# Gated cross-attention with a ternary feed-forward part: the whole feed-forward part behind the last maximum, a new order of the first two batches, and roots and offsets half a step apart

## The chip, the cores and the metric

The kernel runs on one core of a Trainium2 chip. The metric is device time in microseconds (us) of one execution. The engines in the profile are PE (TensorE), PEld (its weight loads), DVE (VectorE), ACT (ScalarE), POOL (GpSimd) and SP (SyncE, which issues most transfers). Each engine works through its own list in order, and semaphores order the lists among themselves.

## The reference

```python
# x: (16, 128, 256), ctx: (16, 128, 64)
def xattn(q, k, v):                 # 32 query heads, 8 key heads, 8 features each, G = 4
    scores = einsum('bkgsd,bktd->bkgst', qh, kh) / sqrt(8)
    return einsum('bkgst,bktd->bkgsd', softmax(scores), vh)    # k = v = ctx
def ffn(x):                         # 256 -> 1024 -> 256
    hidden = relu(einsum('bsd,hd->bsh', x, sign(up_weight)) * up_scale)
    return einsum('bsh,dh->bsd', hidden, sign(down_weight)) * down_scale * output_scale
x = x + tanh(g_xattn) * xattn(layernorm(x), ctx, ctx)
return x + tanh(g_ffn) * ffn(layernorm(x))
```

## The kernel before

The tokens stay in SBUF (`X`), and the order of each engine's work is written out by hand in a loop over steps t, each with eight blocks c, one for each key head.

**Attention.** A batch b goes through a pipeline of several steps. GpSimd normalises its queries (`layer_norm`, L328), makes the high half (`high_queries`, L341) and the low half (`low_queries`, L316); transposing transfers on SP's queue bring them into `QT` (`stacked`, L226). Batches 0 and 1 are transposed on TensorE instead (`stack`, L926), with the normalisation and the high halves on ScalarE. TensorE computes the scores of a head (`scores`, L948) and VectorE its negated row maximum (`maxima`, L766); `scores(u)` waits for `maxima(u - 4)`, since it writes the same quarter of PSUM. There are 128 maxima, eight for each batch, and in step t VectorE makes those of batch t + 1 (from its fourth on) and the first of batch t + 2. For each half of a batch, GpSimd scales and splits the maxima (`shift_halves`, L361 to L366), TensorE transposes them (`shift_back`, L997), VectorE copies them out (`shift_out`, L773) and a transfer puts them into rows of `QT` (`shifts`, L240). In step t TensorE then computes batch t's transposed and shifted scores (`shifted`, L962), ScalarE its exponentials (L592), TensorE its sums (`sums`, L976), ScalarE a copy (L596), TensorE the way back (`queries_back`, L984), VectorE the division (`normalise`, L780 and L784), and GpSimd adds the result to `X` (`add_attention`, L350).

**First layer norm.** VectorE takes statistics (L658) and aggregates four batches at a time (`aggregates`, L664, and `VE1`, L666); GpSimd raises to the power of -0.5 (`inverse_roots`, L311); VectorE makes the offsets from it (`offsets`, L672). `inverse_roots(3)` and `(4)` stand at the end of GpSimd's list of steps 3 and 7, `offsets(3)` and `(4)` right behind the first maximum of steps 4 and 8.

**Feed-forward part.** It works on four groups of four batches, and on eight blocks of 128 hidden units in each: 32 blocks g. A group is prepared by statistics (`norm_batch`, L706; `aggregate_group`, L713 and L715), a root on GpSimd (`root_group`, L373), `offsets_group` (L721), `apply_batch` on ScalarE (L499), the high and the low half (`high_group`, `low_group`: on GpSimd for group 0, on VectorE at L728 and L734 for the others), and two transposing transfers (`tokens`, L258). For a block, TensorE multiplies by the signs of the up weights (`up`, L1021, four matmuls), ScalarE forms the hidden values in single precision (`HF`, L554) and their high half (`HP`, L563), VectorE the low half (`hidden_low`, L738), and TensorE multiplies by the signs of the down weights (`down`, L1038, eight matmuls). In blocks 0 to 5, VectorE makes `HF` itself (`first_low`, L745). After each group VectorE scales and adds the outputs (L753, L761) and SP stores them.

**Where the two overlap.** Group 0 is prepared during steps 7 to 12, and `up(0)` to `up(6)` and `down(0)` to `down(4)` stand between the blocks of steps 14 and 15. Step 16 holds the rest of group 0 and the last `normalise`. Groups 1 to 3 follow in a loop in which TensorE's list is `up(g)`, `down(g - 2)`.

Of the kernel before, what the change touches and what calls it, by code (L numbers as in the profile page):

```python
# [19 lines left out]
def flamingo_kernel(nc: bass.Bass, x, ctx_in, g_xattn, g_ffn, up_w, down_w, up_s, down_s, out_s, out):  # L20
# [5 lines left out]
    D = 8  # L26
# [17 lines left out]
    with es:  # L44
# [6 lines left out]
        def sem(name):  # L51
# [57 lines left out]
        NA1 = sb("NA1", [128, B], fp32)  # L109
        VR1 = sb("VR1", [128, B], fp32)  # L110
        JK = sb("JK", [128, E], fp32)
# [13 lines left out]
        PXh = PX[:, :].bitcast(fp16)  # L125
# [23 lines left out]
        mean_ready, var_ready, nb2_ready = sem("mean_ready"), sem("var_ready"), sem("nb2_ready")  # L149
# [7 lines left out]
        q_ready, hi_ready, lo_ready = sem("q_ready"), sem("hi_ready"), sem("lo_ready")  # L157
# [8 lines left out]
        sign_done, ut_ld, dt_ld = (sem(n) for n in ("sign_done", "ut_ld", "dt_ld"))  # L166
# [5 lines left out]
        up_done, hf_ready, hfd_ready, hh_ready, hl_ready, down_done, y_done = (  # L172
            sem(n) for n in ("up_done", "hf_ready", "hfd_ready", "hh_ready", "hl_ready", "down_done", "y_done"))
# [17 lines left out]
        def up_bank(g):  # L191

            return g % 2 if g < 8 else (g - 6) % 4
# [7 lines left out]
        def _(sp):  # L201
# [17 lines left out]
            def stacked(b, r):  # L219

                sp.wait_ge(lo_ready, b + 2)
# [20 lines left out]
            def up_signs(h):  # L242

                sp.wait_ge(sign_done, 4)
                sp.dma_start_transpose(UT[:, 4 * h:4 * h + 4, :, :].rearrange("p k c n -> p (k c) n"),
                                       SU[:, 4 * h:4 * h + 4, :].rearrange("p k f -> p (k f)")).then_inc(ut_ld, 16)
# [14 lines left out]
            for t in range(-1, B + 1):  # L261
# [38 lines left out]
        def _(pool):  # L300
# [13 lines left out]
            def low_queries(b, rows):  # L314

                nc.gpsimd.tensor_tensor(  # L316
# [6 lines left out]
            def layer_norm(b, n):  # L323

                pool.wait_ge(nb_ready, n + 1)
                pool.wait_ge(lo_ready, halves_of(b - 2))
# [48 lines left out]
            def high_group(n):  # L375

                pool.wait_ge(xn_ready, GB * n + GB)
                nc.gpsimd.tensor_copy(XH[:, 0, :, :], XN[:, :, :]).then_inc(xh_ready, 1)

            def low_group(n):  # L380

                pool.wait_ge(xh_ready, n + 1)
                nc.gpsimd.tensor_tensor(XH[:, 1, :, :], XN[:, :, :], XH[:, 0, :, :], ALU.subtract).then_inc(xl_ready, 1)

# [22 lines left out]
            nc.gpsimd.memset(va[1][:, :, :, 0:16], 0.0).then_inc(v_ready, 1)  # L407
            rest_of_keys()
            inverse_roots(1)
            nc.gpsimd.memset(va[1][:, :, :, 17 + D:32], 0.0).then_inc(v_ready, 1)  # L410
            low_keys()
            pool.wait_ge(hi_ready, halves_of(1))
            low_queries(1, slice(0, QH))

            for t in range(-1, B + 1):
                if t == 0:
                    inverse_roots(2)
                if has(t, 1):
                    shift_halves(t + 1, 0)
                if t == -1:  # L420
                    pool.wait_ge(hi_ready, halves_of(2))
                    low_queries(2, slice(0, QH))
                    shift_halves(0, 1)
                if has(t, 4):
                    layer_norm(t + 4, 1 if t + 4 < GB else (t + 4) // GB + 1)
                    high_queries(t + 4)
                if t >= 0 and has(t, 1):
                    shift_halves(t + 1, 1)
                if has(t, -2):
                    add_attention(t - 2)  # L430
                if has(t, 4):
                    pool.wait_ge(hi_ready, halves_of(t + 4))
                    low_queries(t + 4, slice(0, QH))
# [7 lines left out]
                if t == B - 2:  # L441
                    root_group(1)

            add_attention(B - 1)
            root_group(2)
# [4 lines left out]
        def _(act):  # L450
# [31 lines left out]
            def statistics(b):  # L482

                act.wait_ge(ld_x[b // GB + 1], 16)
                if b > GB:
                    act.wait_ge(var_ready, b - GB)
                nc.scalar.activation(JK[:, :], X[:, b, :], ACT.Identity, scale=-1.0 / (16 * E),
                                     accum_out=NA1[:, b:b + 1]).then_inc(mean_ready, 1)
                act.wait_ge(mean_ready, b - GB + 1)
# [632 lines left out]
```

## Time and profile before

| what | before |
|---|---|
| median of 3 runs (lowest, highest) | 209.68 us (209.29, 212.36) |
| the profiled execution, its own time | 211.87 us |
| its span, first to last instruction | 210.1 us |
| busy, share of the span: PE, DVE, ACT, POOL | 82%, 76%, 66%, 49% |
| mean granted TensorE clock | 0.899 of full |

The times of rows and the shares are those of the one profiled execution. Full clock of TensorE is 2.4 GHz and its lower level 1.2 GHz. A matmul's busy time is modelled, so starts of consecutive blocks say more than the ends. An engine's idle time counts only where something on the way to the end waits for that engine.

### The profile page before, as it was taken

What the parts mean: (1) busy time and instruction counts of PE and PEld (TensorE: products, weight loads), DVE (VectorE), ACT (ScalarE), POOL (GpSimd) and SP (SyncE); (2) the same over time, 40 slices, a digit from 0 to 9 for tenths busy, and PEclk for the clock granted to TensorE, in tenths of its full rate; (3) what the DMA queues carried; (4) which work ended last, traced back from release to release, by engine and by line L of the source; (5) the groups of instructions that cost most, each with busy time, mean ns of one, the idle gap of its engine ahead of it and who ended that gap; (6) DMA issues with size and microseconds to landing.
All of it is one profiled execution on the core that took longest, in us unless ns stands there. A gap on an engine that the chain in (4) does not pass through costs nothing.

```text
span 210.1 us, 4191 instructions
## 1 busy us (share of the span) xinstructions
PE 173.1 (82%) x1441; PEld 94.3 (45%) x1441; DVE 160.3 (76%) x356; ACT 139.1 (66%) x247; POOL 102.8 (49%) x209
## 2 busy tenths in 40 slices
PE   3837699599598897987999976989959899999990
PEld 3616345344334443442444431244525566566660
DVE  7595997969699996898999991685482794955644
ACT  2976156568568788366898773578634869877650
POOL 5696976748967898497885940311013002000000
PEclk9985557979969999699999995799996999999998
DMA  5995547838846954228395864200040051080302
GB/s 109 259 355 206 101 62 144 96 63 153 105 90 116 129 107 76 53 58 103 63 95 103 81 139 91 40 15 3 0 100 3 0 145 55 3 170 29 101 3 100
DMA packets 59061, 19.55 MB, mean 93 GB/s; under 512 B 53536, under 2 KB 58784, under 8 KB 59040
## 3 DMA queue, kind: packets, MB, share of 16 engines
q1 hardware_dynamic: 57280, 19.01, 46.2%
q10 hardware_dynamic: 1760, 0.27, 0.9%
q8 instruction: 12, 0.20, 0.4%
q14 instruction: 9, 0.07, 0.1%
HBM read 4.86 MB, written 2.10 MB: 33 GB/s over the span
## 4 chain that ended last, share of the span: by engine, by line
PE 40%; DVE 21%; POOL 12%; ACT 11%; issue 6%; DMA 6%; SPq 2%; ACTq 0%; POOLq 0%; DVEq 0%
PE PO L976 9%; DVE NM L766 7%; PE PSA L1021 5%; PE PT L962 5%; DMA QT<-MT 4%; POOL QS L316 3%; PE PT L1038 3%; DVE HP L738 3%; PE PSB L1038 3%; PE PX L984 3%; ACT HP L563 3%; PE PSA L948 3%; ACT HF L554 3%; PE PSB L948 2%; ACT P L592 2%
## 5 line engine op out<-in xcount | busy, mean ns | idle before, releaser
L592 ACT ACTIVATE P<-PT 128x512 f32<-128x512 f32 x128 | 70.4, 596 | 33.4 <-PE PT L962 31.8
L962 PE MATMUL PT<-QT,KTA 64*128 64x512 f16 x128 | 45.1, 416 | 9.5 <-DMA QT<-MT 4.2
L766 DVE TENSOR_REDUCE NM<-PSA 128x4 f32<-128x512 f32 x64 | 43.0, 672 | 0.0
L766 DVE TENSOR_REDUCE NM<-PSB 128x4 f32<-128x512 f32 x64 | 41.0, 671 | 0.3 <-PE PSB L948 0.2
L976 PE MATMUL PO<-P,VA 128*32 128x512 f32 x256 | 38.4, 674 | 0.8 <-ACT OS L596 0.6
L738 DVE TENSOR_TENSOR HP<-HF,HP 128x512 f16<-128x512 f32 x32 | 22.0, 690 | 19.1 <-ACT HP L563 18.9
L948 PE MATMUL PSA<-KTA,QT 64*128 64x128 bf16 x256 | 26.4, 232 | 6.0 <-DVE NM L766 5.8
L948 PE MATMUL PSB<-KTA,QT 64*128 64x128 bf16 x256 | 27.3, 235 | 2.0 <-DVE NM L766 1.9
L962 PEld LDWEIGHTS PT<-QT,KTA 64*128 64x128 bf16 x128 | 12.1, 97 | 37.3 <-ACT P L592 15.3
L316 POOL TENSOR_TENSOR QS<-Q,QS 128x768 f16<-128x768 f32 (+1 forms) x17 | 27.2, 1603 | 2.0 <-ACT QS L530 1.9
L1021 PE MATMUL PSA<-XT,UT 128*128 128x512 f16 x80 | 22.0, 400 | 1.8 <-DMA UT<-SU 1.8
L350 POOL TENSOR_TENSOR X<-X,AO 128x128 f32<-128x128 f32 x32 | 13.9, 456 | 17.6 <-DVE AO L784 17.6
L361 POOL TENSOR_SCALAR MS<-NM 128x16 f32<-128x16 f32 x32 | 8.6, 268 | 25.4 <-PE PX L997 23.8
L948 PEld LDWEIGHTS PSA<-KTA,QT 64*128 64x128 f16 x256 | 16.0, 99 | 9.1 <-issue 7.3
L948 PEld LDWEIGHTS PSB<-KTA,QT 64*128 64x128 f16 x256 | 17.0, 100 | 4.7 <-DVE NM L766 4.5
L1038 PE MATMUL PSB<-DT,HP 128*128 128x256 f16 x128 | 17.4, 281 | 0.5 <-DVE HP L738 0.5
L1038 PE MATMUL PT<-DT,HP 128*128 128x256 f16 x128 | 16.4, 273 | 1.3 <-DVE HP L738 1.1
L1038 PEld LDWEIGHTS PSB<-DT,HP 128*128 128x128 f16 x128 | 12.4, 101 | 6.2 <-issue 1.7
L1038 PEld LDWEIGHTS PT<-DT,HP 128*128 128x128 f16 x128 | 12.3, 98 | 6.5 <-DVE HP L738 2.5
L596 ACT COPY OS<-PO 128x512 f32<-128x512 f32 x16 | 9.4, 585 | 7.9 <-PE PO L976 7.8
L984 PE MATMUL PX<-IDF,OS 128*128 128x128 f32 x64 | 11.0, 296 | 3.3 <-DVE AO L784 2.6
L373 POOL TENSOR_TENSOR RS<-VE,HALF 128x4 f32<-128x4 f32 x4 | 4.5, 1120 | 17.1 <-DVE VE L715 17.1
(104 smaller groups left out, 253.7 us busy)
## 6 DMA issues: line engine op xcount, KB each, us to landing
out<-X SPq DMA_DIRECT2D x8, 256.0 KB, 2.3
X<-in_x SPq DMA_DIRECT2D x3, 512.0 KB, 10.6
UW<-in_L_ffn_up_weight SPq DMA_DIRECT2D x1, 1024.0 KB, 10.1
DW<-in_L_ffn_down_weight SPq DMA_DIRECT2D x1, 1024.0 KB, 9.9
QT<-MT SPq DMA_DIRECT2D x32, 8.0 KB
QT<-QS SPq DMA_TRANSPOSE x28, 3.1
CTX<-in_ctx SPq DMA_DIRECT2D x1, 384.0 KB, 5.6
X<-in_x SPq DMA_DIRECT2D x1, 384.0 KB, 6.8
```

Source lines behind the costliest of these rows:

```text
L316: nc.gpsimd.tensor_tensor(QS[b % 2][:, rows, 1, 0:ONE].rearrange("p h (r d) -> p h r d", d=D), Q[b % 2][:, rows, :].rearrange("p h (o d) - ...
L350: last = nc.gpsimd.tensor_tensor(xs, xs, AO[b % 2][:, :, :, s, :].rearrange("p g c d -> p c g d"), ALU.add)
L592: nc.scalar.activation(P[t % 2][:, c, :], PT_[c % 2][:, :], ACT.Exp, scale=SCALE).then_inc(exp_done, 1)
L596: nc.scalar.copy(OS[(t - 1) % 2][:, :], PO[:, :]).then_inc(os_ready, 1)
L738: nc.vector.tensor_tensor(HP[g % 4][:, 1, :], HF[g % 2][:, :], HP[g % 4][:, 0, :], ALU.subtract).then_inc(hl_ready, 1)
L766: nc.vector.tensor_reduce(NM[b % 2][:, c // 4, c % 2, c // 2 % 2, :], PSU[u % 4].rearrange("p (g t) -> p g t", g=G), AX.X, ALU.max, negate ...
L948: last = nc.tensor.matmul(PSU[u % 4][:, g * 128:(g + 1) * 128], QT[b % 4][rows, c // 2, g * 128:(g + 1) * 128], KTA[rows, b, c // 2 * 128: ...
L962: nc.tensor.matmul(PT_[c % 2][:, :], KTA[rows, b, c // 2 * 128:c // 2 * 128 + 128], QT[b % 4][rows, c // 2, :], start=True, stop=True).the ...
L976: last = nc.tensor.matmul(PO[32 * c:32 * c + 32, :], VA[:, b, j * 32:j * 32 + 32], P[b % 2][:, j, :], start=hf == 0, stop=hf == 1)
L984: last = nc.tensor.transpose(PX[:, g * 128:(g + 1) * 128], OS[b % 2][:, g * 128:(g + 1) * 128], IDF[:, :])
L1021: last = nc.tensor.matmul(UB[up_bank(g)], UT[:, k, c, :], XT[n % 2][:, p, :, c, :], start=(p == 0 and c == 0), stop=(p == 1 and c == FC - 1))
L1038: last = nc.tensor.matmul(YB[n % 2][i // 2][:, i % 2 * E:i % 2 * E + E], HP[g % 4][:, p, i * 128:(i + 1) * 128], DT[:, :, k, :], start=(k ...
```

## The change

All 32 blocks of the feed-forward part now come behind the last maximum, which stands in block 4 of step 14. Step 16 is gone. Group 0 and group 1 are prepared by VectorE alone, in steps 14 and 15, with `apply_batch` as a tensor_scalar there (only the roots stay on GpSimd); groups 2 and 3 are prepared as before, at other blocks. All blocks take the same way through ScalarE, and `up` goes round four banks throughout. In the first two batches the low halves of the queries move from GpSimd to VectorE, the first shift goes ahead of batch 1's transposition, and ScalarE normalises ahead of `middle` and `keys_out(1)`. `VE1`, `VE2` and `UN` are made by scalar_tensor_tensor in place of tensor_scalar. The roots 3 and 4 move to the middle of GpSimd's steps 2 and 6, the offsets to block 4 of steps 3 and 7. The transfers of keys from batch 6 on are issued one step later, and those of the signs about one step earlier.

```diff
 # SP
+            for t in range(-1, B):
...
                 if t == B - 3:
-                    up_signs(0)
-                    tokens(0, 0)
+                    up_signs(1)
                 if t == B - 2:
-                    up_signs(1)
-                    down_signs(0)
+                    down_signs(1)
...
+                if t == B - 4:
+                    up_signs(0)
                 if t == B - 3:
-                    tokens(0, 1)
-                if t == B - 2:
-                    down_signs(1)
-                if 0 <= t <= 5:
-                    keys(t + 2)
+                    down_signs(0)
+                if t in (0, 2, 3, 4, 5, 6):
+                    keys(2 if t == 0 else t + 1)
-            for p in range(2):
-                tokens(1, p)
+            for n in range(2):
+                for p in range(2):
+                    tokens(n, p)
 # GpSimd
             inverse_roots(0)
-            for r in range(2):
-                pool.wait_ge(hi_ready, r + 1)
-                low_queries(0, slice(16 * r, 16 * r + 16))
...
+            inverse_roots(1)
             rest_of_keys()
-            inverse_roots(1)
...
+            shift_halves(0, 0)
+            low_queries(2)
             low_keys()
-            pool.wait_ge(hi_ready, halves_of(1))
-            low_queries(1, slice(0, QH))
+            shift_halves(0, 1)
...
+                if t == B - 2:
+                    root_group(0)
                 if has(t, 4):
                     layer_norm(t + 4, 1 if t + 4 < GB else (t + 4) // GB + 1)
                     high_queries(t + 4)
+                if t in (2, 6):
+                    inverse_roots(3 + t // 6)
                 if t >= 0 and has(t, 1):
                     shift_halves(t + 1, 1)
+                if t == B - 1:
+                    root_group(1)
...
-                if t in (3, 7):
-                    inverse_roots(3 + t // 7)
-                if t == B - 7:
-                    root_group(0)
-                if t == B - 4:
-                    high_group(0)
-                    low_group(0)
 # ScalarE
+            hidden(0)
+            act.wait_ge(pv_done, 2 * B)
+            nc.scalar.copy(OS[(B - 1) % 2][:, :], PO[:, :]).then_inc(os_ready, 1)
+            for g in range(1, NG * HK):
+                hidden(g)
+                if g in (3, 4):
+                    apply_batch(2, 2 * (g - 3))
+                    apply_batch(2, 2 * (g - 3) + 1)
...
 # VectorE
-                nc.vector.tensor_scalar(VE1[:, STAT[n]], MV1[:, STAT[n], 1], EPS, None, ALU.add).then_inc(ve_ready, 1)
+                nc.vector.scalar_tensor_tensor(VE1[:, STAT[n]], MV1[:, STAT[n], 1], EPS, MV1[:, STAT[n], 1], ALU.add,
+                                               ALU.max).then_inc(ve_ready, 1)
...
+            def apply_batch(n, i):
+                b = n * GB + i
...
+                nc.vector.tensor_scalar(XN[:, i, :], X[:, b, :], RS2[:, b:b + 1], NB2[:, b:b + 1], ALU.mult,
+                                        ALU.add).then_inc(xn_ready, 1)
...
+            for r in range(2):
+                low_queries(0, slice(16 * r, 16 * r + 16), r + 1)
...
+                            low_queries(1, slice(0, QH), halves_of(1))
+                            shift_out(0, 0)
...
-                    if (t, c) == (4, 0):
-                        offsets(3)
-                    if (t, c) == (8, 0):
-                        offsets(4)
+                    if (t, c) in ((3, 4), (7, 4)):
+                        offsets(3 + t // 7)
...
+                    if t == B - 2 and c == 5:
+                        norm_batch(0)
+                        norm_batch(1)
+                    if t == B - 2 and c == 6:
+                        norm_batch(2)
+                        norm_batch(3)
                         aggregate_group(0)
+                    if t == B - 2 and c == 7:
+                        output_factors()
+                        for b in range(GB, GB + 2):
+                            norm_batch(b)
                         offsets_group(0)
+                        for i in range(GB):
+                            apply_batch(0, i)
+                    if t == B - 1:
+                        if c == 1:
+                            high_group(0)
+                            low_group(0)
+                        if c == 2:
+                            for b in range(GB + 2, 2 * GB):
+                                norm_batch(b)
+                            aggregate_group(1)
+                        if c == 5:
+                            for b in range(2 * GB, 3 * GB):
+                                norm_batch(b)
+                            aggregate_group(2)
+                            offsets_group(1)
+                            for i in range(GB):
+                                apply_batch(1, i)
+                        if c == 7:
+                            high_group(1)
+                            low_group(1)
+            hidden_low(0)
+            normalise(B - 2)
+            hidden_low(1)
+            normalise(B - 1)
 # TensorE
                     if t == -1 and c == 0:
+                        shift_back(0, 0)
                         stack(1, 0, QBANK1[0])
...
-                    if t == B - 2 and c in (1, 3, 5, 7):
-                        up(c // 2)
-                    if t == B - 1:
-                        if c in (1, 3, 5):
-                            up(4 + c // 2)
-                        if c in (0, 2, 4, 6, 7):
-                            down({0: 0, 2: 1, 4: 2, 6: 3, 7: 4}[c])
...
+                    if (t, c) == (B - 1, 6):
+                        up(0)
+                    if (t, c) == (B - 1, 7):
+                        pe.wait_ge(ao_ready, B - 2)
+                        queries_back(B - 2)
+            up(1)
+            sums(B - 1, 1)
+            down(0)
+            pe.wait_ge(ao_ready, B - 1)
+            queries_back(B - 1)
+            up(2)
+            down(1)
+            up(3)
+            for g in range(4, NG * HK + 2):
                 if g < NG * HK:
                     up(g)
                 down(g - 2)
```

## Rows read from the trace of the kernel before

**Rows 1.** The page, part 2: busy tenths and granted clock in 40 slices of 5.25 us.
```profile
PE   3837699599598897987999976989959899999990
DVE  7595997969699996898999991685482794955644
PEclk9985557979969999699999995799996999999998
```

**Rows 2.** Stretches of four steps: length, busy us of PE, PEld, DVE, ACT, POOL, clock, DMA.
```profile
54.49:63.86 9.37, 7.26 (x63) 3.26 (x63) 7.65 (x18) 5.44 (x10) 6.92 (x16) 0.82 0.55 108
82.66:91.91 9.25, 7.38 (x63) 3.34 (x63) 7.50 (x20) 4.93 (x10) 6.25 (x13) 0.82 0.37 71
99.74:105.82 6.08, 5.69 (x63) 2.88 (x63) 5.72 (x14) 5.33 (x10) 5.54 (x13) 1.00 0.42 82
105.82:111.87 6.05, 5.45 (x63) 2.96 (x64) 6.01 (x14) 5.69 (x12) 5.50 (x13) 1.00 0.83 88
```

**Rows 3.** The waits (total us, times, longest); then the timeline around roots (start, us).
```profile
DVE NB L672 <- POOL RS L311: 4.1, 2, 2.1
...
54.60 1.04 POOL L311 TENSOR_TENSOR RS<-VE,HALF 128x4 f32<-128x4 f32 x1
...
88.66 0.21 DVE L773 COPY MT<-PX 32x128 f16<-32x128 f16 x1 [0.73 <-PE PX L997]
...
100.11 0.16 DVE L721 SCALAR_TENSOR_TENSOR NB<-MV,RS 128x4 f32<-128x4 f32 x1 [0.32 <-POOL RS L373]
```

**Rows 4.** Timeline of VectorE and GpSimd at the start, and the last maximum.
```profile
6.95 1.77 POOL L316 TENSOR_TENSOR QS<-Q,QS 128x384 f16<-128x384 f32 x2 [1.73 <-ACT QS L530]
...
10.50 0.74 DVE L666 TENSOR_SCALAR VE<-MV 128x3 f32<-128x3 f32 x1
...
18.05 0.69 DVE L826 COPY QT<-PT 128x1024 f16<-128x1024 f16 x1 [1.43 <-PE PT L926]
...
23.55 1.64 POOL L316 TENSOR_TENSOR QS<-Q,QS 128x768 f16<-128x768 f32 x1
23.70 1.51 DVE L666 TENSOR_SCALAR VE<-MV 128x4 f32<-128x4 f32 x1
...
125.42 0.69 DVE L766 TENSOR_REDUCE NM<-PSB 128x4 f32<-128x512 f32 x1 [0.21 <-PE PSB L948]
```

**Rows 5.** VectorE's groups by line (busy us, mean ns, idle before), and one group's statistics.
```profile
L738 DVE TENSOR_TENSOR HP<-HF,HP 128x512 f16<-128x512 f32 x32 | 22.0, 690 | 19.1 <-ACT HP L563 18.9
L784 DVE TENSOR_TENSOR AO<-PX,RC 128x256 f32<-128x256 f32 x16 | 6.8, 425 | 0.6
L780 DVE RECIPROCAL RC<-PX 128x32 f32<-128x32 f32 x16 | 5.5, 344 | 1.5 <-PE PX L984 1.5
L734 DVE TENSOR_TENSOR XH<-XN,XH 128x1024 f16<-128x1024 f32 x3 | 3.7, 1221 | 0.0
...
154.12 1.40 DVE L706 BATCH_NORM_STATS2 ST<-X 128x6 f32<-128x256 f32 x4
155.55 0.38 DVE L713 BATCH_NORM_AGGREGATE MV<-ST 128x2 f32<-128x6 f32 x4
```

**Rows 6.** Landing of the token transposes (page, part 6); then TensorE's timeline behind step 13.
```profile
XT<-XH SPq DMA_TRANSPOSE x8, 2.9
...
125.48 0.66 PE L984 MATMUL PX<-IDF,OS 128*128 128x128 f32 x4
...
157.47 1.91 PE L1021 MATMUL PO<-XT,UT 128*128 128x512 f16 x4
160.82 1.03 PE L1021 MATMUL PX<-XT,UT 128*128 128x512 f16 x4
162.55 1.03 PE L1021 MATMUL PSA<-XT,UT 128*128 128x512 f16 x4
164.29 1.03 PE L1021 MATMUL PSA<-XT,UT 128*128 128x512 f16 x4
...
201.00 1.03 PE L1021 MATMUL PSA<-XT,UT 128*128 128x512 f16 x4
```

More of the change, by code:

```diff
@@ L124, in flamingo_kernel @@
         PX = pb("PX", [128, 512], fp32)
-        PXh = PX[:, :].bitcast(fp16)
+        MBANK = [b[:, :].bitcast(fp16) for b in (PO, PX)]
         PSP = [PSA, PSB]
@@ L165, in flamingo_kernel @@
         rc_ready, ao_ready, x1_ready = sem("rc_ready"), sem("ao_ready"), sem("x1_ready")
-        sign_done, ut_ld, dt_ld = (sem(n) for n in ("sign_done", "ut_ld", "dt_ld"))
+        sign_done, dt_ld = sem("sign_done"), sem("dt_ld")
+        ut_ld = [sem(f"ut_ld{i}") for i in range(2)]
         um_ready, umt_done, uma_ready, umb_done, us_step, un_ready, cs_ready = (
@@ L191, in up_bank, with shift_bank @@
         def up_bank(g):
-            return g % 2 if g < 8 else (g - 6) % 4
+            return g % 4
+        def shift_bank(b):
+            return MBANK[0][0:32, 768:896] if b == 0 else MBANK[1][0:32, 0:128]
         def halves_of(b):
@@ L312, in inverse_roots, with low_queries @@
                                         ALU.pow).then_inc(rs_ready, 1)
-            def low_queries(b, rows):
+            def low_queries(b):
+                rows = slice(0, QH)
+                pool.wait_ge(hi_ready, halves_of(b))
                 nc.gpsimd.tensor_tensor(
@@ L576, in _ @@
                            QBANK[1][:, 0:1024]).then_inc(qt_ready[1], 1)
-            middle()
             layer_norm(1, 1)
             high_queries(1, slice(0, QH))
-            keys_out(1)
             layer_norm(2, 1)
             high_queries(2, slice(0, QH))
+            middle()
+            keys_out(1)
             stacked_out(1)
             values()
-            for t in range(B + 1):
+            for t in range(B):
                 for c in range(NC):
-                    if has(t, 0):
-                        act.wait_ge(t_done, NC * t + c + 1)
-                        if t >= 2 and c % 4 == 0:
-                            act.wait_ge(pv_done, 2 * (t - 2) + c // 4 + 1)
-                        nc.scalar.activation(P[t % 2][:, c, :], PT_[c % 2][:, :], ACT.Exp,
-                                             scale=SCALE).then_inc(exp_done, 1)
+                    act.wait_ge(t_done, NC * t + c + 1)
+                    if t >= 2 and c % 4 == 0:
+                        act.wait_ge(pv_done, 2 * (t - 2) + c // 4 + 1)
+                    nc.scalar.activation(P[t % 2][:, c, :], PT_[c % 2][:, :], ACT.Exp,
+                                         scale=SCALE).then_inc(exp_done, 1)
                     if c == 3 and has(t, -1):
@@ L653, in low_twice, with low_queries @@
                 nc.vector.tensor_copy(KP[:, ks, 1, :], KP[:, ks, 0, :]).then_inc(k_twice, 1)
+            def low_queries(b, rows, done):
+                dve.wait_ge(hi_ready, done)
+                nc.vector.tensor_tensor(
+                    QS[b % 2][:, rows, 1, 0:ONE].rearrange("p h (r d) -> p h r d", d=D),
+                    Q[b % 2][:, rows, :].rearrange("p h (o d) -> p h o d", o=1).to_broadcast(
+                        [128, rows.stop - rows.start, 3, D]),
+                    QS[b % 2][:, rows, 0, 0:ONE].rearrange("p h (r d) -> p h r d", d=D),
+                    ALU.subtract).then_inc(lo_first, 1)
             def statistics(b, n):
@@ L802, in _ @@
             aggregates(1)
-            for t in range(-2, B + 1):
+            for t in range(-2, B):
                 for c in range(NC):
@@ L863, in _ @@
-                    if t == B - 1 and c == 7:
-                        hidden_low(6)
-                    if t == B and c == 0:
-                        high_group(1)
-                        low_group(1)
-                    if t == B and c == 2:
-                        hidden_low(7)
-                        for b in range(2 * GB, 3 * GB):
-                            norm_batch(b)
-                        aggregate_group(2)
-                    if t == B and c == 6:
-                        normalise(B - 1)
+                        for i in range(GB):
+                            apply_batch(0, i)
@@ L876, in _ @@
+            hidden_low(0)
+            normalise(B - 2)
+            hidden_low(1)
+            normalise(B - 1)
             dve.wait_ge(cs_ready, 1)
-            for g in range(HK, NG * HK):
+            for g in range(2, NG * HK):
                 hidden_low(g)
                 n, k = g // HK, g % HK
+                if g == 2:
+                    offsets_group(2)
                 if k == 1:
@@ L1052, in _ @@
             pe.wait_ge(k_out[0], 1)
-            for t in range(-2, B + 1):
+            for t in range(-2, B):
                 for c in range(NC):
@@ L1075, in _ @@
                             sums(t - 1, 1)
-                        if has(t, 1):
+                        if t >= 0 and has(t, 1):
                             shift_back(t + 1, 0)
```

232 lines of the change are left out of this document (83 added, 149 removed).

## The prediction

> **What bounds the kernel now.** I first read the page's slices [rows 1]: until 125 us VectorE is at 9 tenths or near it in most slices, and after 157 us TensorE is (page, part 1: 82% of the span against VectorE's 76%). So the span has a front, set by VectorE's 128 maxima, a middle in which neither engine is full, and a back set by TensorE. Next I cut the front into steps t, from one batch's first exponential to the next's, with the view by stretches [rows 2]. Two steps that nothing disturbs take 6.08 and 6.05 us, with VectorE busy 5.72 and 6.01, TensorE 5.69 and 5.45, GpSimd 5.54 and 5.50. That is a floor which three engines share. Steps 4 and 8 take 9.37 and 9.25 with hardly more work in them, so 3.3 and 3.2 us in them are waiting. The waits say for what [rows 3]: VectorE's `offsets` (L672) waited twice for GpSimd's `pow` (L311), 4.1 us together. In the program, `inverse_roots(3)` and `(4)` end GpSimd's list of steps 3 and 7, behind `low_queries`, while VectorE asks for them as the first thing of steps 4 and 8. Nothing on VectorE can pass the waiting instruction, so all its maxima queue behind it, and behind them the scores, the exponentials and the sums.
>
> The last maximum ends at 125.42 + 0.69 = 126.1 us, which I call M [rows 4]. From M to the end are 84.0 us. In the undisturbed back, a hidden block (its `up` and its `down`, half each) takes 1.74 us at full clock, and 38.45 / 21 = 1.83 us with the short waits at each group's turn, from the start of up(10) at 162.55 to that of up(31) at 201.00. From there to the end are 9.1 us [rows 6].
>
> **The front, part by part.**
> - *Start.* `low_queries` of batches 0 and 1 moves from GpSimd to VectorE. GpSimd's two halves took 1.77 [rows 4]. On VectorE I interpolate between 512 elements in 0.69 and 1024 in 1.22 [rows 5]: 0.56 for a half, 0.96 for the whole of batch 1. The first half gains 0.3, the second stands ahead of the copy of the queries and costs 0.2. `VE` becomes a scalar_tensor_tensor: 0.74 and 1.51 [rows 4] against 0.16 for the same form in L721 [rows 3], −0.6 and −1.35. The 1.43 that VectorE waited for batch 1's transposes [rows 4] goes, since they depended on GpSimd's `low_queries(1)`; in its place VectorE has that 0.96 itself, and I allow 0.2 for new waits around the first shift, which now stands ahead of them on TensorE. Sum: −0.3 + 0.2 − 0.6 − 1.35 − 1.45 + 0.95 + 0.2 = −2.3.
> - *Roots and offsets.* The roots go behind `high_queries` in steps 2 and 6, the offsets to block 4 of steps 3 and 7. That leaves more than half a step, about 4 us, for a `pow` of 1.04 [rows 3]. The waits go: −4.1. Behind the waiting `pow` GpSimd now holds the second half's shift, but its last maximum comes about as late, so I take nothing for it. The clock fell in both steps, to a mean of 0.82 [rows 2], and a shift came late afterwards (0.73 at 88.66 [rows 3]); of the excess of 3.3 and 3.2, beyond the 2.0 each, I count 1.2 in all.
> - *Work moved behind M.* Four statistics (1.40), their aggregation (0.38 and 0.16, 0.55 [rows 5, 3]), the offset (0.16) with its wait (0.32 [rows 3]) and `output_factors` (four small dependent instructions, the widest over 256 elements, which took 0.42 in L784 [rows 5]; I take 1.0) leave VectorE's front: −3.4. ScalarE's and GpSimd's share of the group 0 preparation leaves too; neither set the pace, so nothing.
> - *Keys one step later.* Their transposes share a queue with the shifts; batch 2i needs them several steps on. Nothing either way.
>
> M comes at 126.1 − 2.3 − 4.1 − 1.2 − 3.4 = 115.1.
>
> The `VE` term is where a rule and the trace can part. The row: `VE` took 1.51 beside a GpSimd operation that began 0.15 earlier and ended almost with it [rows 4]. The Trainium skill, SBUF — State Buffer, Who interferes with whom, says that VectorE and GpSimd share a port pair under an exclusive lock, and that a VectorE instruction with two SBUF inputs contends with a GpSimd one that reads SBUF. The new form has two such inputs, so by that rule it could wait as before and M would be 1.9 later; the row agrees for the old form, and no row here shows the new one beside GpSimd.
>
> **The back, part by part.** Group 0 no longer runs inside steps 14 and 15; all 32 blocks follow M. What stands between M and the first `hidden_low` on VectorE, in its own order: two `normalise` (2 × 0.77), twelve statistics (3 × 1.40), three aggregations (3 × 0.55), two offsets (0.3), factors (1.0), two shifts (0.4), two high halves (2 × 0.69), two low halves (2 × 1.22) [rows 5] (a high half, a cast of 1024 elements to half precision, I take as the 0.69 of L738), and eight `apply_batch`, new on VectorE. For these the ends are 0.16 [rows 3] and 1.51 (if each waits as `VE` did); GpSimd has little left there, so I take 0.42, L784's time for the same 256 elements [rows 5]: 3.4. Sum: 1.5 + 4.2 + 1.65 + 0.3 + 1.0 + 0.4 + 1.4 + 2.45 + 3.4 = 16.3.
>
> Its inputs are there in time. Group 0's halves end at about M + 8.8, its transposes land 2.9 later [rows 6], so up(0) starts at about M + 11.7. The last exponentials, two of which queue behind up(0) or its neighbour on TensorE, end near M + 14, ScalarE's first hidden block near M + 15. So VectorE is last: `hidden_low(0)` runs until M + 17.0, down(0) starts at M + 17.1. Then TensorE does, in order, down(0), the return of the last queries, up(2), down(1), up(3): 4 × 0.87 + 0.66 = 4.1 [rows 6], and up(4) starts at M + 21.2. The other 27 starts at 1.83 bring up(31) to M + 70.6, and 9.1 more the end: M + 79.7.
>
> TensorE is thinly used from M to M + 17, and in the kernel before the granted clock fell at both such places, for about one and a half slices from 126 us and part of one at 157 us [rows 1]. At the lower level (1.2 GHz) a block takes 160.82 − 157.47 = 3.35 [rows 6] instead of 1.74, 1.6 more. I take 2.0, between 0 (all hidden behind VectorE's 16.3) and 5 (three blocks exposed). The back: 81.7, against 84.0.
>
> **Sum.** 115.1 + 81.7 = 196.8 us of span. The profiled execution took 211.87 for a span of 210.1, so 198.6 for one like it; it was 2.2 above the median of 209.68, and I expect 196.5 as the median. The measurement of this kernel can tell about 2% from no change.
>
> **The rivals.**
> - *The shared floor holds the front.* GpSimd needs 5.5 of each 6.05 [rows 2]; with the `pow` in mid-step its shifts come late and TensorE's queue, in order, holds the scores. Then half of the front's 11.0 is lost: 202. For it: three engines within 0.5 of each other. Against it: in steps 10 and 11 no such wait is seen. 0.15.
> - *The hand-over is long.* The eight applies wait for GpSimd, 1.1 more each, and three blocks run at 1.2 GHz: +9 + 3 = 208, no change that could be told. For it: `VE`. Against: GpSimd does only four roots, four additions and one shift in that stretch. 0.08.
> - *The lower clock lasts, and the kernel is slower.* The feed-forward part was half covered by the attention; now each block is bare, so each one at 1.2 GHz costs 1.6. Eight in a row eat the gain (13.2 / 1.6), eleven make it slower by 2%; twelve give 215.8. For it: the clock did stay low through three whole slices from 16 to 31 us [rows 1]. Against: there TensorE kept waiting, and at 126 and 157 us it rose again once the blocks ran back to back. 0.04. The Trainium skill, TensorE: Matmul & The Clock Gate, HAM oscillation, warns of just such waits, which throttle the clock again and again; the trace agrees on the falls, and every fall behind 40 us ended.
> - *More than counted.* The clock holds throughout and the residual waits of the front, some 4 us, go with the stalls: 191. 0.13.
>
> **How the numbers follow.** My forecast has 0.60, with its own range of 193 to 200.5 (1.9 for `VE`, 2 down and 3 up for the clock, 1 to 2 for the applies). The range wanted reaches over the first rival and to the last: 190.5 to 204. Faster by over 2% means under 205.5: 0.60 + 0.15 + 0.13 = 0.88; within 2%: 0.08; slower: 0.04.
>
> **What would show it.** VectorE's wait for the root gone, and steps 4 and 8 near 6.5; `VE` short; the first maximum near 10.4 and the last ending near 115; up(0) some 12 us and up(4) some 21 us behind it, with `hidden_low(0)` released by VectorE's own queue; 1.83 per block from then on. It would be wrong if M fell by under 7 us, if GpSimd or the shifts appeared as VectorE's releaser in steps 2 to 9, or if the clock stayed at the lower level for more than three blocks.

## The result and the profile after

| | before | after |
|---|---|---|
| median (lowest, highest) beside each other | 211.02 us (209.29, 212.87) | 200.18 us (199.24, 201.94) |
| ratio, 95% interval | | 0.9501 [0.9403, 0.96] |
| the profiled execution, its span | 211.87, 210.1 us | 199.24, 197.4 us |
| mean granted TensorE clock | 0.899 | 0.938 |

The ratios and their intervals are formed from the faster executions alone, those within some 1.5% of the fastest of their kernel, and the medians from all: the kernel before took 206 to 213 us from one execution to another, and its traced one, 211.87, is among the longer.

The change is 4 to 5% faster (run again as e0 and e15 below: 0.954 and 0.9594): 200.18 against a forecast of 196.5, inside the range of 190.5 to 204. The sum of the span came out at 197.4 for a forecast of 196.8, but not by the steps that were put down. The start missed by 5.2 us in one direction, the front and the back by 1.9 and 2.7 in the other; that they nearly cancelled is luck.

The page after, part 2 (40 slices, here of 4.9 us), to be held against [rows 1]:

```profile
PE   3757869868979899888898886898999799999990
DVE  7797899799999999999999989997477865646544
PEclk9996555899999999999999999699999999999999
```

VectorE is now at 9 tenths in nearly every slice from 39 to 133 us. The two dents in TensorE's clock around 59 and 88 us are gone, and behind 40 us only one slice, from 123 to 128 us, falls to 0.6.

Three stretches show where the time went: start (to the first exponential), front (from there to the end of the last maximum, M), back. The view by stretches: length, busy us of PE, PEld, DVE, ACT, POOL, granted clock, DMA share, GB/s. First before:

```profile
0.00:24.51 24.51, 15.05 (x128) 10.86 (x128) 18.87 (x51) 13.34 (x21) 18.01 (x30) 0.78 0.71 209
24.51:126.11 101.60, 85.90 (x861) 42.87 (x861) 91.00 (x206) 73.83 (x138) 76.80 (x166) 0.90 0.63 98
126.11:210.10 83.99, 72.19 (x453) 40.55 (x452) 50.43 (x101) 51.94 (x89) 7.96 (x14) 0.93 0.22 54
```

and after:

```profile
0.00:27.37 27.37, 17.27 (x130) 13.01 (x131) 22.71 (x51) 13.21 (x21) 15.78 (x27) 0.79 0.69 198
27.37:118.41 91.04, 79.62 (x863) 40.88 (x861) 87.19 (x197) 72.83 (x135) 71.95 (x162) 0.95 0.61 105
118.41:197.40 78.99, 68.10 (x452) 39.82 (x450) 53.79 (x119) 52.76 (x89) 9.08 (x15) 0.97 0.25 58
```

The start is 2.9 us *longer*, the front 10.6 shorter, the back 5.0 shorter. VectorE's work in the start rose by 3.8 us (18.87 to 22.71). The low halves of the queries, which it now makes itself, are 2.0 of that (1.02 and 0.96 in L621). A cast and an offset that take longer, shown in the next section, are another 2.5, and `VE` takes less.

Steps 4, 8, 10 and 11 after, the same view as [rows 2]:

```profile
55.61:62.15 6.54, 5.54 (x63) 2.79 (x63) 6.50 (x14) 5.38 (x10) 5.45 (x13) 1.00 0.75 146
80.70:86.61 5.91, 5.30 (x63) 2.69 (x61) 5.67 (x13) 5.35 (x11) 5.36 (x13) 1.00 0.47 90
92.61:98.54 5.93, 5.32 (x63) 2.79 (x63) 5.78 (x14) 4.83 (x10) 5.38 (x13) 1.00 0.47 91
98.54:104.50 5.96, 5.35 (x63) 2.82 (x63) 5.80 (x13) 4.83 (x9) 5.41 (x13) 1.00 0.53 80
```

Steps 4 and 8 fell from 9.37 and 9.25 to 6.54 and 5.91, the clock in them from 0.82 to 1.00, and steps 10 and 11 are a little below their 6.08 and 6.05. The wait for the root [rows 3] no longer stands among VectorE's waits.

### The profile page after: what moved, and what is told of

It is laid out like the page before. It is cut to its first block, busy times and chain, and to the rows that moved or that the text cites. A ratio compares the mean times of both kernels' runs of the same rounds, so it can differ in the third digit from the quotient of the medians.

```text
span 197.4 us, 4175 instructions
## 1 busy us (share of the span) xinstructions
PE 165.0 (84%) x1441; PEld 93.7 (47%) x1441; DVE 163.7 (83%) x364; ACT 138.8 (70%) x245; POOL 96.8 (49%) x204
## 4 chain that ended last, share of the span: by engine, by line
PE 37%; DVE 28%; issue 11%; DMA 7%; POOL 6%; ACT 6%; SPq 2%; POOLq 1%; ACTq 0%
PE PO L967 9%; DVE NM L743 8%; DMA QT<-MT 7%; PE PT L953 5%; PE PT L1024 4%; PE PSA L1007 4%; PE PX L975 3%; DVE X L738 3%; DVE YS L730 3%; DVE HP L724 2%; ACT P L561 2%; PE PSB L1024 2%; PE PSB L939 2%; PE PSA L939 2%; DVE ST L631 2%
## 5 line engine op out<-in xcount | busy, mean ns | idle before, releaser
L953 PE MATMUL PT<-QT,KTA 64*128 64x512 f16 x128 | 43.3, 407 | 9.0 <-DMA QT<-MT 4.6
L967 PE MATMUL PO<-P,VA 128*32 128x512 f32 x256 | 35.8, 632 | 2.6 <-ACT OS L565 2.4
L939 PE MATMUL PSB<-KTA,QT 64*128 64x128 bf16 x256 | 26.8, 233 | 1.6 <-DVE NM L743 1.6
L320 POOL TENSOR_TENSOR QS<-Q,QS 128x768 f16<-128x768 f32 x14 | 23.5, 1681 | 0.1
L939 PEld LDWEIGHTS PSA<-KTA,QT 64*128 64x128 f16 x256 | 16.3, 99 | 6.3 <-issue 3.2
L1024 PE MATMUL PSB<-DT,HP 128*128 128x256 f16 x128 | 16.6, 273 | 1.0 <-DVE HP L724 0.9
L1007 PE MATMUL PSA<-XT,UT 128*128 128x512 f16 x64 | 16.4, 379 | 0.0
L524 ACT ACTIVATE HF<-PSA,UN 128x512 f32<-128x512 f32 x16 | 11.0, 686 | 5.6 <-PE PSA L1007 4.4
L565 ACT COPY OS<-PO 128x512 f32<-128x512 f32 x15 | 8.8, 586 | 4.1 <-PE PO L967 4.1
```

The source lines that it names most:

```text
L320: nc.gpsimd.tensor_tensor(QS[b % 2][:, rows, 1, 0:ONE].rearrange("p h (r d) -> p h r d", d=D), Q[b % 2][:, rows, :].rearrange("p h (o d) - ...
L524: nc.scalar.activation(HF[g % 2][:, :], UB[up_bank(g)], ACT.Relu, scale=UN[:, k:k + 1]).then_inc(hf_ready, 1)
L939: last = nc.tensor.matmul(PSU[u % 4][:, g * 128:(g + 1) * 128], QT[b % 4][rows, c // 2, g * 128:(g + 1) * 128], KTA[rows, b, c // 2 * 128: ...
L953: nc.tensor.matmul(PT_[c % 2][:, :], KTA[rows, b, c // 2 * 128:c // 2 * 128 + 128], QT[b % 4][rows, c // 2, :], start=True, stop=True).the ...
L967: last = nc.tensor.matmul(PO[32 * c:32 * c + 32, :], VA[:, b, j * 32:j * 32 + 32], P[b % 2][:, j, :], start=hf == 0, stop=hf == 1)
L1007: last = nc.tensor.matmul(UB[up_bank(g)], UT[:, k, c, :], XT[n % 2][:, p, :, c, :], start=(p == 0 and c == 0), stop=(p == 1 and c == FC - 1))
```

## Why the start became longer

Timeline of the start after (start, us, engine, line, operation, idle before):

```profile
5.24 0.95 POOL L401 MEMSET VA<- 128x1024 f32 x1
5.40 1.34 DVE L772 CAST KP<-KR 128x256 bf16<-128x256 f32 x1
6.12 0.47 POOL L402 MEMSET VA<- 128x448 f32 x1
...
11.57 0.16 DVE L639 SCALAR_TENSOR_TENSOR VE<-MV 128x3 f32<-128x3 f32 x1
...
12.71 1.64 POOL L386 TENSOR_TENSOR KR<-CTX,KP 128x768 f32<-128x768 f32 x1
12.78 1.58 DVE L646 SCALAR_TENSOR_TENSOR NB<-MV,RS 128x3 f32<-128x3 f32 x1
...
16.17 0.96 DVE L621 TENSOR_TENSOR QS<-Q,QS 128x768 f16<-128x768 f32 x1
16.25 1.00 POOL L368 TENSOR_SCALAR MS<-NM 128x16 f32<-128x16 f32 x1 [1.90 <-DVE NM L743]
...
18.20 0.21 DVE L750 COPY MT<-PO 32x128 f16<-32x128 f16 x1 [1.07 <-PE PO L986]
```

Three of these operations had their own price before, in rows of its timeline that no argument ahead of the result used:

```profile
5.33 0.29 DVE L795 CAST KP<-KR 128x256 bf16<-128x256 f32 x1
...
12.42 0.15 DVE L672 SCALAR_TENSOR_TENSOR NB<-MV,RS 128x3 f32<-128x3 f32 x1
...
17.00 0.26 POOL L361 TENSOR_SCALAR MS<-NM 128x16 f32<-128x16 f32 x1
```

So an operation beside one of the other engine, VectorE with GpSimd or the reverse, was held three times: the cast of the keys behind two memsets, which ran from 5.24 to 6.59 (+1.05), `offsets(1)` behind `rest_of_keys` (+1.43, both ending at 14.35), and GpSimd's scaling of the first shift behind VectorE's `low_queries(1)` (+0.74). The first two are tested below; the third rests on these rows. It then delays the shift's way over TensorE, for which VectorE waits 1.07 at 18.20. `VE` itself is short, 0.16 in place of 0.74, though not by its form: GpSimd stood idle at 11.57, as it did at 27.82, where the next `VE`, of 128x4, took 0.16 too. Run e4 below has the new form beside GpSimd.

The Trainium skill, SBUF — State Buffer, Who interferes with whom, says that a VectorE instruction with two SBUF inputs contends with a GpSimd instruction that reads SBUF, and that the one issued first keeps the shared ports for its whole length. The trace agrees: `offsets(1)` began 0.07 behind the 1.64 of L386 and ended with it. The prediction weighed that rule for `VE` alone, not for the instructions that the change brought next to each other.

## The experiments

The ratios are against the kernel before, run on the same chip beside the experiment; "beside" means this below.

**The roots put back**, in the changed kernel (e1), and **the roots alone**, in the kernel before (e2).

```diff
-                if t in (2, 6):
-                    inverse_roots(3 + t // 6)
...
+                if t in (3, 7):
+                    inverse_roots(3 + t // 7)
...
-                    if (t, c) in ((3, 4), (7, 4)):
-                        offsets(3 + t // 7)
+                    if (t, c) in ((4, 0), (8, 0)):
+                        offsets(3 + t // 8)
```

> The changed kernel with one part undone: inverse_roots(3) and (4) again at the end of GpSimd's steps 3 and 7, offsets(3) and (4) again behind the first maximum of steps 4 and 8. Theory A (the front is set by VectorE, so that every wait of it reaches the end): the two waits of 2.0 us and what followed them come back, 5.3 us in all, so 205.5 us, and VectorE waits about 2 us at each of the two offsets. Rival B (a floor shared by three engines, with slack that takes up part of a wait): half of that, about 203 us. Rival C (the root waits were hidden): 200 us, no change.

> The kernel before with this one part alone: roots 3 and 4 in the middle of GpSimd's steps 2 and 6, their offsets in block 4 of steps 3 and 7. Theory A: 5.3 us faster than before, about 205 us, steps 4 and 8 near 6.5 us. Rival B: 2 to 3 us faster, with new waits of VectorE for the shifts in steps 2 to 9. Rival C: no change.

e1: 204.57 us, 0.9845 [0.9747, 0.9943]. e2: 204.85, 0.9854 [0.9744, 0.9964]; the kernel before beside them had a median of 208.71. In e1 VectorE waits for the root again, at the old places (timeline of VectorE):

```profile
55.64 0.16 DVE L646 SCALAR_TENSOR_TENSOR NB<-MV,RS 128x4 f32<-128x4 f32 x1 [2.01 <-POOL RS L313]
...
83.35 0.16 DVE L646 SCALAR_TENSOR_TENSOR NB<-MV,RS 128x4 f32<-128x4 f32 x1 [2.45 <-POOL RS L313]
```

and its steps 4 and 8 (view by stretches) are again what they were, at the clock of before:

```profile
54.46:63.78 9.32, 7.21 (x63) 3.31 (x63) 7.54 (x17) 5.45 (x10) 6.73 (x15) 0.82 0.53 103
82.17:91.44 9.27, 7.16 (x63) 3.47 (x63) 7.31 (x17) 5.46 (x11) 6.59 (x14) 0.82 0.36 72
```

In e2 they take 6.72 and 6.08. So the roots are the cause of those stalls, and the aftermath belongs to them: the 4.5 us of waits cost 2.78 + 3.36 = 6.1 us of steps (9.32 − 6.54 and 9.27 − 5.91). In the whole front that is 5.7 (96.73 us in e1, 91.04 after). In time the roots alone are worth 1.5% by e2's ratio, some 3.0 us, with an interval of 0.7 to 5.3 (3.9 by the medians, 208.71 − 204.85). By its time alone that can't be told from Rival B's 2 to 3; but the new waits for the shifts that B expects are not there (VectorE waits 2.3 us for them in e2's front, 4.5 before).

**The start put back** in the changed kernel (e3), and **the move alone** (e4: e3 with the roots put back too; of the change it holds only the feed-forward part behind M, the form of `VE`, `VE2` and `UN`, and the new places of the transfers of keys and signs). Of the edit that puts the start back, the main lines:

```diff
 # GpSimd
             inverse_roots(0)
+            for r in range(2):
+                pool.wait_ge(hi_ready, r + 1)
+                first_low_queries(0, slice(16 * r, 16 * r + 16))
...
             rest_of_keys()
+            inverse_roots(1)
...
 # VectorE
-                            low_queries(1, slice(0, QH), halves_of(1))
-                            shift_out(0, 0)
+                            largest_of_all()
...
 # TensorE
-                        shift_back(0, 0)
                         stack(1, 0, QBANK1[0])
```

> The changed kernel with the first two batches in the order of the kernel before (low halves of batches 0 and 1 on GpSimd, the first shift behind batch 1's transposition, middle and keys_out(1) where they were, memsets where they were; the scalar_tensor_tensor forms stay). Theory A: the new order costs what the trace shows, the thirteenth maximum at 27.9 us instead of 25.7, so without it the kernel is 2 to 3 us faster than the changed one, about 197.5 us. Rival B (the prediction's step: the new order gains 2.3): 202.5 us. Rival C: the lost time at the start is taken up later by slack, no change.

> The changed kernel with both the start and the roots undone, so the feed-forward part behind the last maximum and the new forms of VE1, VE2 and UN alone. Theory A: the parts add, so that this is e3 plus 5.3 us, 202.5 to 203 us, and it beats the kernel before by some 8 us: 3.4 of work taken out of VectorE's front and 5.0 of the way from the last maximum to the end (79.0 instead of 84.0). Rival B (the overlap that is given up costs as much as it saves): within 2 us of the kernel before, about 210 us.

e3: 198.48, 0.9536 [0.9431, 0.9641]. e4: 203.12, 0.9789 [0.9692, 0.9887]. So the move alone gives 2.1% by e4's ratio, some 4.4 us with an interval of 2.3 to 6.4 (5.6 by the medians, 208.71 − 203.12), where 8 were expected. On top of the roots it gives 6.4 (204.85 − 198.48, e2 and e3), and the roots on top of it 4.6 (203.12 − 198.48), with a front of 92.64 us in e3 for 98.28 in e4. Where the move gains is read between e2 and e3, which both have the old start and the new roots. Front and back of e2 (view by stretches):

```profile
24.50:118.72 94.22, 81.01 (x861) 41.00 (x861) 90.83 (x206) 73.82 (x138) 76.80 (x166) 0.96 0.64 105
118.72:202.40 83.68, 71.14 (x453) 40.51 (x452) 50.39 (x100) 52.13 (x89) 7.96 (x14) 0.94 0.22 54
```

In e3 the front took 92.64 and the back 79.02, so they are 1.6 and 4.7 shorter. e4 also has the new form of `VE` beside GpSimd (timeline):

```profile
23.62 1.64 POOL L320 TENSOR_TENSOR QS<-Q,QS 128x768 f16<-128x768 f32 x1
23.78 1.50 DVE L653 SCALAR_TENSOR_TENSOR VE<-MV 128x4 f32<-128x4 f32 x1
```

It takes 1.50 where the old form took 1.51 [rows 4]: the form gains nothing there.

**The collisions taken away** one by one: the memsets ahead of the first root (e5), `rest_of_keys` behind `offsets(1)` (e6), both (e7), beside the changed kernel (e0).

```diff
                 pool.wait_ge(kb_hi, 1)
+                pool.wait_ge(nb_ready, 2)
...
-            inverse_roots(0)
             nc.gpsimd.memset(va[1][:, :, :, 0:16], 0.0).then_inc(v_ready, 1)
             nc.gpsimd.memset(va[1][:, :, :, 17 + D:32], 0.0).then_inc(v_ready, 1)
+            inverse_roots(0)
```

> The changed kernel as it is, on the same chip as the three kernels after it, so that differences of one or two us can be read. Expected: 200 us, and in the trace the same waits at the start as before (the cast of KR near 5.4 us 1.3 long, the offset near 12.8 us 1.6 long).

> The changed kernel with the two remaining memsets of VA on GpSimd ahead of inverse_roots(0), where GpSimd waits 1.7 us, instead of behind it. Theory A (VectorE's cast of KR to half precision waited for GpSimd's memset: 1.34 us instead of 0.29): the cast takes 0.3 again and the first maximum and all behind it come 1.05 earlier, 199 us. Rival B (the cast waits for something else, or the loss is taken up behind it): no change, 200 us.

> The changed kernel with rest_of_keys on GpSimd held until offsets(1) is done. Theory A (the scalar_tensor_tensor of offsets(1), both of whose tensors lie in SBUF, waited for the end of GpSimd's tensor_tensor in rest_of_keys: 1.58 us instead of 0.15): offsets(1) takes 0.15, batch 1's normalisation and the second maximum come 1.4 earlier, 198.8 us. Rival B (offsets(1) waited for the root's semaphore): offsets(1) stays at 1.5 and nothing changes. Rival C: the instruction gets short, but batch 1's shift is then late, since GpSimd's list is 0.3 later: under 0.5 us gained.

> Both of the two edits together. Theory A (both waits stand on the way from the start to the last maximum, and VectorE is full behind them): 2.4 us faster than the changed kernel, 197.7 us, with the last maximum ending near 116.0. Rival B (the start has slack behind it: with the thirteenth maximum earlier, TensorE at its lower clock and the first shifts set steps 0 to 2): under 1 us, 199.5 us.

e0: 199.19, 0.954 [0.9464, 0.9616]. e5: 200.21, 0.9592 [0.9494, 0.969]. e6: 199.53, 0.9561 [0.9483, 0.9638]. e7: 199.68, 0.9575 [0.9466, 0.9684]. The single operations shrank as expected, e5's cast and e6's offset (timelines of the two):

```profile
5.39 0.29 DVE L772 CAST KP<-KR 128x256 bf16<-128x256 f32 x1
```

```profile
12.78 0.16 DVE L647 SCALAR_TENSOR_TENSOR NB<-MV,RS 128x3 f32<-128x3 f32 x1 [0.34 <-POOL RS L313]
```

but no time came of it. In e5 VectorE then waits 0.57 for the load of the next batches, and the first exponential is no earlier (26.87 against 26.57 in e0). In e6 it is: from the first maximum to the first exponential are 14.27 (e7: 14.30) against 15.72 in e0. That distance is 13.34 to 13.36 with the start of before, in all six traces that have it, and 15.48 to 15.72 with the new one. So of the 2.1 to 2.4 that the new start costs between these two points, 1.4 is `offsets(1)`. Yet e6 and e7 gained nothing in time. Their profiled executions lost it again in the front (93.5 and 92.5 us, 91.0 after). Steps 9 and 10 of e6 (view by stretches):

```profile
85.09:92.61 7.52, 5.37 (x67) 2.98 (x67) 6.47 (x14) 5.34 (x11) 6.73 (x16) 1.00 0.63 79
92.61:99.67 7.06, 6.61 (x63) 3.07 (x59) 5.31 (x11) 4.83 (x9) 4.71 (x10) 0.76 0.38 72
```

They took 6.00 and 5.93 after. In step 9 TensorE waited 1.9 us for the transfer of one shift (0.4 after), and in step 10 the clock fell. In e7 step 9 took 7.50, also with one such wait of 1.9, which is all that its front is longer than the one after. But e0 has it too, the kernel after unchanged: 7.30, with a wait of 1.7. So the late transfer comes without the edits too. What makes it late, and whether it ate the gain in the executions that were not traced, stays open.

**The halves of group 1** (L713, L720) behind the last division in place of ahead of `hidden_low(0)`: in the changed kernel (e12), and with the start of before (e13).

```diff
-                        if c == 7:
-                            high_group(1)
-                            low_group(1)
...
             normalise(B - 1)
+            high_group(1)
+            low_group(1)
```

> The changed kernel, but VectorE makes the halves of group 1 (L713, L720: 0.69 + 1.23 us) behind the last division instead of ahead of the first hidden_low. My reading of the hand-over (A): the first down waits 0.65 for hidden_low(0), which stands right behind low_group(1) in VectorE's queue; but ScalarE's high half of block 0 ends only at 133.42, 0.57 before hidden_low(0) starts, and sums(15, 1) ends right ahead of that down. So A gives some 0.5 of the 1.92: down(0) at M + 15.8 instead of M + 16.3, M to the end 78.5 instead of 79.0, time 199 (ratio to before near 0.952). Rival (B): VectorE's queue is the whole hand-over, as the prediction had it, and all 1.9 comes: M to the end 77.1, time 197.5, ratio 0.943. Rival (C): the halves then come late, hidden_low(1) or a later one waits behind them, and it is 0.5 to 1.5 slower.

> The changed kernel with the start of before (its first two batches in the order of before) and the halves of group 1 behind the last division. If the start is worth nothing at the end (A), as the first run with the old start said (198.5, 0.954), this is as the run beside it: 0.950 to 0.954. If the old start is really better by the 1 us by which its ninth to sixteenth maxima come earlier (B), it is 1 us faster than the run beside it, 0.945 to 0.949. If it is worse by the waits that the change took away at the start (C), 1 to 2 us slower.

e12: 199.76, 0.9608 [0.9545, 0.9671]. e13: 197.38, 0.9476 [0.9432, 0.952]. In e12 `hidden_low(0)` waits for ScalarE instead, and the halves come in the way of a later block (timeline):

```profile
133.36 0.69 DVE L724 TENSOR_TENSOR HP<-HF,HP 128x512 f16<-128x512 f32 x1 [2.01 <-ACT HP L533]
...
137.89 1.36 DVE L720 TENSOR_TENSOR XH<-XN,XH 128x1024 f16<-128x1024 f32 x1
...
140.17 1.05 PE L1023 MATMUL PSB<-DT,HP 128*128 128x256 f16 x8 [0.81 <-DVE HP L724]
```

In e12 the first `hidden_low` is no earlier (M + 15.7, M + 15.6 after); the mean clock of its back was 0.94, where after had 0.97. In e13 it is:

```profile
130.31 0.69 DVE L738 TENSOR_TENSOR HP<-HF,HP 128x512 f16<-128x512 f32 x1 [1.15 <-ACT HP L547]
...
137.12 1.05 PE L1034 MATMUL PSB<-DT,HP 128*128 128x256 f16 x8 [0.81 <-DVE HP L738]
```

With M at 115.49 this is M + 14.8, and `down(0)` comes at M + 15.6 instead of M + 16.3. Then `down(2)` waits 0.81 for VectorE, and the back is 79.0 us, as after. So what the edit gains it gives back, and no difference can be told. What the pair does show is the start. The stretches of e12, then of e13:

```profile
0.00:26.97 26.97, 15.50 (x130) 11.42 (x131) 22.70 (x51) 13.24 (x21) 15.78 (x27) 0.75 0.72 201
26.97:117.68 90.71, 79.68 (x863) 40.54 (x861) 87.07 (x197) 72.74 (x135) 71.97 (x162) 0.96 0.61 106
```

```profile
0.00:24.57 24.57, 15.11 (x128) 10.83 (x128) 18.62 (x52) 13.32 (x22) 18.00 (x30) 0.77 0.71 208
24.57:115.49 90.92, 80.21 (x863) 41.22 (x863) 87.43 (x193) 72.80 (x135) 72.58 (x163) 0.95 0.66 109
```

Equal fronts, and a start 2.4 us shorter with the order of before; the medians stand 2.4 apart too, with intervals that don't meet. The first run with the old start (e3) had shown less, 0.7 against e0, which had not run beside it, so the old start was run once more beside the changed kernel, without the moved halves:

> The changed kernel with the start of before alone (roots, offsets, the moved feed-forward part and the halves as changed), beside the changed kernel itself on one chip. (A) The start carries through: with the old start the first exponential comes at 24.6 us instead of 26.6 to 27.4, and both fronts take 91 us from there to the last maximum, as in the two runs just made (115.49 - 24.57 = 90.9, 117.68 - 26.97 = 90.7). Then this is 2.4 us faster than the run beside it: near 197.5 against 199.8. (B) What the old start saves is taken up by the steps behind it, as in its first run (117.69 - 25.04 = 92.7 to the last maximum): 0 to 0.7 us, 198.5 to 199.5, and the 2.4 of the last pair came from the halves of group 1, which go with the old start in some way that I do not see.

> The changed kernel itself, unchanged, on the same chip as the run with the old start: 199.2 to 200.2, the first exponential at 26.6 to 27.4, the last maximum 91 us behind it. By (A) of the run beside it, it is 2.4 us slower than that run; by (B) at most 0.7.

e14: 198.27, 0.9488 [0.9421, 0.9556]. e15: 200.17, 0.9594 [0.954, 0.9649]. That is 1.9 us by the medians and 2.2 by the ratios, the intervals just overlapping; with the pair before it, the new start costs about 2. Both versions with the old start (197.38 and 198.27) beat the version with the new start beside them. The front of 91 us that was expected of e15 was not seen: its traced execution, at 203.15 the longest of seven, took 94.7, so this pair is read by its times alone. e14 shows something else (its first two stretches):

```profile
0.00:24.68 24.68, 17.27 (x128) 12.74 (x128) 18.61 (x52) 13.34 (x21) 18.03 (x30) 1.00 0.70 208
24.68:116.48 91.80, 80.12 (x863) 41.21 (x863) 88.15 (x193) 72.90 (x135) 72.83 (x163) 1.00 0.63 107
```

In this execution TensorE had the full clock from the first instruction to M, and neither stretch is shorter than e13's at 0.77 and 0.95. And of e13's six executions one had a mean clock of 0.995: it took 197.37, the others, at 0.929 to 0.943, 197.13 to 197.72. As far as these tell, the lower clock between 13 and 34 us, as e13's trace has it, costs the end nothing. Behind M it seems to cost something: the back took 79.0 at 0.97 and 0.98 (after, e13), and 79.6 and 79.9 at 0.94 (e14, e12).

## The prediction, step by step

- **Start, −2.3: wrong, +2.9 in the trace and about +2 in time.** This is the step that failed. The first maximum came at 11.88 for a forecast of 10.4, and M at 118.4 for 115.1. It added prices of instructions taken from the places where they stood, and moved them next to others. The −1.95 for the form of `VE` was an error of cause: 0.74 and 1.51 were waits for GpSimd, and e4's new form waits as long (1.50). At 11.57 and 27.82 the wait is gone because GpSimd stands idle, and 1.43 of it comes back at `offsets(1)`. The 0.2 allowed for the shift was 1.07, and the cast's 1.05 wasn't looked for. The rival that bears on it, `VE` waiting as before with M 1.9 later, was the right worry at the wrong instruction.
- **Roots and offsets, −5.3: right in the traces, less in time.** Waits gone, steps 4 and 8 at 6.54 and 5.91 for "near 6.5", clock 1.00 in both. In the traces the front is 5.6 and 5.7 shorter for it (e4 and e3, e1 and after), in time the two pairs give some 3.0 and 4.6.
- **Work moved and the back, −3.4 and −2.3: about right in sum, both parts mis-sized.** Against the −5.7, the two pairs give some 4.4 and 6.4 in time. Between the traces of e2 and e3 the front shrinks by 1.6 only and the back by 4.7. The back came at 79.0 for a forecast of 81.7: the 2.0 for the clock didn't come (the fall behind M lies in the slice from 123 to 128 us, ahead of `up(0)` at 130.28), and 0.7 more was gained.
- **Front as a whole:** −10.6 from the first exponential on, where −8.7 was counted; 1.9 more, of which steps 4 and 8 hold 0.9 (2.83 + 3.34 = 6.2 for 5.3), and steps 10 and 11, 0.15 and 0.09 shorter, a little. The largest other parts are steps 9 (7.83 to 6.00) and 2 (7.22 to 5.90). Step 9 is no safe gain: the same kernel took 7.30 for it in e0.
- **The hand-over: the times right, VectorE's queue the last to release it by 0.6 us only.** The timeline behind M:

```profile
122.95 1.66 DVE L705 TENSOR_SCALAR XN<-X,RS,NB 128x256 f32<-128x256 f32 x4
...
130.28 1.04 PE L1007 MATMUL PSA<-XT,UT 128*128 128x512 f16 x4
...
130.70 1.38 DVE L705 TENSOR_SCALAR XN<-X,RS,NB 128x256 f32<-128x256 f32 x4
...
132.73 0.69 ACT L533 ACTIVATE HP<-PSA,UN 128x512 f16<-128x512 f32 x1
132.84 1.23 DVE L720 TENSOR_TENSOR XH<-XN,XH 128x1024 f16<-128x1024 f32 x1
133.99 0.69 DVE L724 TENSOR_TENSOR HP<-HF,HP 128x512 f16<-128x512 f32 x1
...
134.73 1.05 PE L1024 MATMUL PSB<-DT,HP 128*128 128x256 f16 x8 [0.65 <-DVE HP L724]
...
138.70 1.03 PE L1007 MATMUL PSA<-XT,UT 128*128 128x512 f16 x4
...
188.36 1.03 PE L1007 MATMUL PX<-XT,UT 128*128 128x512 f16 x4
```

  With M at 118.41, `up(0)` starts at M + 11.9 (forecast 11.7), `down(0)` at M + 16.3 (17.1), `up(4)` at M + 20.3 (21.2), `up(31)` 49.7 later (49.4), the end 9.0 behind it (9.1). The four applies took 0.41 and 0.35 each, for 0.42. `hidden_low(0)` did start out of VectorE's own queue, at 133.99, but ScalarE's high half of block 0 had ended at 133.42: two limits 0.6 apart. So of the 1.92 that e12 and e13 moved away, little more than 0.6 could come, and what came in e13 was lost again at `down(2)`.
- **From the span to the median: wrong by the size of the noise.** The profiled execution came at 199.24 for a forecast of 198.6, but its median is 200.18, 0.9 above it, where the sum had taken 2.2 off because the execution of before lay 2.2 above the median of three runs. With four runs that median was 211.02, and the 2.2 had shrunk to 0.9: the offset belonged to that one execution, not to the step from a profile to a median.
- **The rivals.** The shared floor didn't hold the front: with GpSimd busy 5.4 the steps take 5.9. The long hand-over and the lasting lower clock didn't come. A total of 200.18 lies close to the 202 of the first rival, but by the start, not by its mechanism.

## What to carry to other kernels

A short VectorE instruction that took ten times its usual time beside a GpSimd one was waiting for it here (1.58 and, held apart in e6, 0.16), and a new order brought the wait to another instruction: when an order is changed, price each pair that comes to stand side by side, not each instruction. A stall of the engine that sets the pace costs more than its wait, here 6.1 us of steps for 4.5, and moving a 1 us producer half a step ahead took back all of it in those steps. Before taking an offset between a profiled execution and a median over into a forecast, see how far such medians move: those of the kernel before lay between 208.71 and 211.02.

## What the runs showed of the hardware that was not expected

Two memsets on GpSimd (0.95 and 0.47) held a VectorE cast to 1.34 in place of 0.29, and a GpSimd instruction of 0.26 took 1.00 beside a VectorE one of 0.96, after and in e6. The granted clock fell in both steps that hold a root wait (0.82 in e1, 0.67 and 0.82 in e4) and stood at 1.00 in the same steps without one (after, e2). And the transfers of the shifts still hold TensorE in the front after, in a few places that differ from execution to execution (waits of TensorE from 36 to 118 us: total us, times, longest):

```profile
PE PT L953 <- DMA QT<-MT: 4.6, 7, 1.7
```

Versions with the same work in the front took between 90.7 (e12) and 93.5 us (e6) for it, and 94.7 in e15's long execution, so a gain of 1 us at the start can't be read from one profile.
